# The skip term's sum over heads as two fp32r products instead of one fp32 product

**Trace summary.** The page is one execution under the profiler, slowest core; times in us unless marked ns, Lnnn a source line. Parts: engine busy times, 40 slices in busy tenths (PEclk is TensorE's granted clock), DMA queues, the critical chain, the costliest instruction groups (busy, mean ns, idle before and its releaser), DMA issues.

```text
span 239.9 us, 6310 instructions
## 1 busy us (share of the span) xinstructions
PE 206.6 (86%) x2418; PEld 162.6 (68%) x2418; DVE 170.8 (71%) x306; ACT 126.3 (53%) x276; POOL 154.4 (64%) x187
## 2 busy tenths in 40 slices
PE   7615847597689999999999999999999999999894
PEld 7403425366477786869695969686968796878783
DVE  6689795776897868796878688777967776733331
ACT  3333748537567267646664575558554724443340
POOL 6866876774797757775796579657945754440130
PEclk9755797679999999999999999999999999999999
DMA  6789960604133151615260525221220000000101
GB/s 156 278 284 343 344 230 24 219 4 153 67 102 122 35 186 44 201 27 196 68 216 6 197 68 184 82 68 67 68 94 19 3 0 27 20 3 0 46 0 44
DMA packets 22213, 25.77 MB, mean 107 GB/s; under 512 B 2664, under 2 KB 18088, under 8 KB 22056
## 3 DMA queue, kind: packets, MB, share of 16 engines
q1 hardware_dynamic: 21616, 24.85, 31.6%
q10 hardware_dynamic: 568, 0.53, 0.7%
HBM read 10.69 MB, written 2.10 MB: 53 GB/s over the span
## 4 chain that ended last, share of the span: by engine, by line
PE 58%; DVE 12%; ACT 10%; issue 9%; POOL 9%; ACTq 0%; POOLq 0%; DVEq 0%
PE out_ps L835 13%; PE unit_ps L792 10%; PE unit_ps L794 8%; PE unit_ps L793 8%; PE g_ps L813 7%; PE unit_ps L902 6%; DVE A L654 4%; ACT gate L517 3%; PE out_ps L909 2%; POOL A L372 2%; DVE h L692 2%; POOL h_lo L378 2%; ACT Gs L482 2%; DVE xT_lo L685 2%; PE turn_ps L861 2%
## 5 line engine op out<-in xcount | busy, mean ns | idle before, releaser
L654 DVE TENSOR_TENSOR A<-g_ps,ins 128x1536 f32<-128x1536 f32 x48 | 84.1, 1752 | 21.5 <-PE g_ps L813 21.4
L372 POOL TENSOR_TENSOR A<-Gs,ins 128x512 f32<-128x512 f32 x48 | 61.8, 1288 | 34.7 <-ACT Gs L482 34.7
L792 PE MATMUL unit_ps<-xT_hi,wgu_hi 128*128 128x256 f32 x176 | 53.2, 302 | 4.3 <-DVE xT_lo L685 2.2
L835 PE MATMUL out_ps<-A,cT_wide 128*32 128x128 f32 (+1 forms) x1024 | 52.1, 347 | 0.0
L793 PE MATMUL unit_ps<-xT_lo,wgu_hi 128*128 128x256 f32 x176 | 49.4, 280 | 0.0
L794 PE MATMUL unit_ps<-xT_hi,wgu_lo 128*128 128x256 f32 x176 | 49.3, 280 | 0.0
L813 PE MATMUL g_ps<-c_stk,v_stk 32*128 32x128 f32 (+1 forms) x512 | 29.2, 325 | 17.3 <-DVE A L654 8.9
L378 POOL TENSOR_TENSOR h_lo<-h,h_hi 128x256 fp32r<-128x256 f32 x32 | 24.6, 770 | 27.7 <-ACT h_hi L528 27.7
L692 DVE SCALAR_TENSOR_TENSOR h<-unit_ps,scal,gate 128x256 f32<-128x256 f32 (+1 forms) x48 | 23.2, 484 | 25.5 <-ACT gate L517 25.3
L813 PEld LDWEIGHTS g_ps<-c_stk,v_stk 32*128 32x128 f32 x512 | 20.0, 200 | 31.1 <-DVE A L654 15.8
L482 ACT ACTIVATE Gs<-g_ps 128x512 f32<-128x512 f32 x48 | 28.8, 601 | 23.1 <-PE g_ps L813 22.8
(11 more groups left out here) (67 smaller groups left out, 295.0 us busy)
## 6 DMA issues: line engine op xcount, KB each, us to landing
ins<-packed SPq DMA_DIRECT2D x29, 256.0 KB, 3.3
c_stk<-c_sp SPq DMA_DIRECT2D x48, 128.0 KB, 2.6
v_stk<-v_sp SPq DMA_DIRECT2D x48, 128.0 KB, 2.1
out<-res SPq DMA_DIRECT2D x16, 128.0 KB, 2.5
wgu<-gate_up SPq DMA_DIRECT2D x1, 1408.0 KB, 7.2
wd<-down SPq DMA_DIRECT2D x1, 640.0 KB, 6.7
ins<-packed ACTq DMA_DIRECT2D x2, 256.0 KB, 4.4
ins<-packed SPq DMA_DIRECT2D x2, 128.0 KB, 2.6
```

Of the source, the lines that this page charges most:

```text
L372: nc.gpsimd.tensor_tensor(by_batch(A[:, a_slot(h, w), RG - 1, :], w), by_batch(Gs[:, w, :], w), T(h, w).unsqueeze(1).broadcast_to([P, n, B ...
L654: nc.vector.tensor_tensor(by_batch(A[:, a_slot(h, w), 0:RG - 1, :].rearrange("p r n -> p (r n)"), w), by_batch(g_ps[:, 0:RG - 1, :].rearra ...
L792: nc.tensor.matmul(dest, w_hi, a_hi, start=first, stop=False)
L835: last = nc.tensor.matmul(out_ps[rg * QUAD:(rg + 1) * QUAD, mb * P:L], w_at, A[:, a_slot(h, w), rg, n * width:(n + 1) * width], start=((mb ...
```

**Timings so far.**

- time, median of 3: 241.96 us (240.89 to 242.04)
- the profiled execution: 241.74 us, span 239.9 us
- PE busy: 206.6 us, 86% of the span
- DVE busy: 170.8 us, 71%
- POOL busy: 154.4 us, 64%
- ACT busy: 126.3 us, 53%
- chain that ended last: PE 58%; DVE 12%; ACT 10%; issue 9%; POOL 9%
- L861, the skip product: x32 records for 16 products, median 379 ns each record
- mean granted TensorE clock: 0.943 of full speed

**Reference program.**

```python
v = layernorm(x)                               # x: (16, 128, 256)
# H = 16 tiles, 8 heads i, j in each; c is ctx_2048
kv = v[b,h,i,:] * c[b,h,j,:]                   # all pairs i, j
y = causal_convolution(kv, k[h]) + kv * bias[h,i]
out[b,h,j,:] = sum_i y[i,j] * c[b,h,i,:]
x = x + tanh(g_xattn) * out
x = x + tanh(g_ffn) * down(silu(gate(layernorm(x))) * up(layernorm(x)))
```

**Modification.** After POOL's multiplication into `vbc`, which now has one buffer instead of two, ACT rounds it to fp32r (`vbc_hi`) and POOL subtracts the rounded part (`vbc_lo`). TensorE multiplies `same_b`, now fp32r, with each of the two into the same bank, after waiting for both. In an even stage the subtraction stands behind `h_low(b, 3)`; in the other stages behind the third quarter mask.

```diff
@@ buffers
-        vbc = sb("vbc", [P, 2, L])
+        vbc = sb("vbc", [P, L])
+        vbc_hi = sb("vbc_hi", [P, 2, L], F32R)
+        vbc_lo = sb("vbc_lo", [P, 2, L], F32R)
...
-        same_b = sb("same_b", [P, P])
+        same_b = sb("same_b", [P, P], F32R)
@@ POOL
                 pool.wait_ge(vb_ready, h + 1)
-                if h >= 2:
-                    pool.wait_ge(skip_done, h - 1)
-                nc.gpsimd.tensor_tensor(vbc[:, h % 2, :], vb[:, h % 2, :], c_row(h), ALU.mult).then_inc(vbc_ready, 1)
+                nc.gpsimd.tensor_tensor(vbc[:, :], vb[:, h % 2, :], c_row(h), ALU.mult).then_inc(vbc_ready, 1)
+
+            def skip_terms_low(h):
+                if not is_tile(h):
+                    return
+                pool.wait_ge(vbc_ready, h + 1)
+                pool.wait_ge(vbc_hi_ready, h + 1)
+                nc.gpsimd.tensor_tensor(vbc_lo[:, h % 2, :], vbc[:, :], vbc_hi[:, h % 2, :].bitcast(F32), ALU.subtract
+                                        ).then_inc(vbc_lo_ready, 1)
...
             skip_terms(0)
             zero_stacks(2)
+            skip_terms_low(0)
...
                 if b is not None:
                     h_low(b, 3)
+                    skip_terms_low(k + 1)
                     inverse_std1(k + 3)
                     c_low(k + 3)
                 else:
                     skip_terms(k + 1)
                 mask_quarter(k, 2)
+                if b is None:
+                    skip_terms_low(k + 1)
@@ ACT
+            def skip_terms_high(h):
+                if not is_tile(h):
+                    return
+                act.wait_ge(vbc_ready, h + 1)
+                if h >= 2:
+                    act.wait_ge(skip_done, h - 1)
+                nc.scalar.activation(vbc_hi[:, h % 2, :], vbc[:, :], ACT.Copy).then_inc(vbc_hi_ready, 1)
...
             v_high(1)
             c_high(2)
+            skip_terms_high(0)
             v_high(2)
...
                 if b is not None:
                     c_high(k + 3)
+                    skip_terms_high(k + 1)
                     silu(b, 4)
...
                     take_quarter(k, 2)
+                    skip_terms_high(k + 1)
                     if a is not None:
                         silu(a, 0)
@@ TensorE, sum_skip
-                pe.wait_ge(vbc_ready, h + 1)
+                pe.wait_ge(vbc_hi_ready, h + 1)
+                pe.wait_ge(vbc_lo_ready, h + 1)
...
-                nc.tensor.matmul(turn_ps[:, 0:L], same_b[:, :], vbc[:, h % 2, :], start=True, stop=True
+                nc.tensor.matmul(turn_ps[:, 0:L], same_b[:, :], vbc_hi[:, h % 2, :], start=True, stop=False)
+                nc.tensor.matmul(turn_ps[:, 0:L], same_b[:, :], vbc_lo[:, h % 2, :], start=False, stop=True
                                  ).then_inc(skip_done, 1)
```

More of the change, by code:

```diff
@@ L176, in flamingo @@
         c_hi_ready, c_lo_ready, cT_ready = sem("c_hi_ready"), sem("c_lo_ready"), sem("cT_ready")
-        vb_ready, vbc_ready, skip_done, skip_ready, xs_ready = (
-            sem("vb_ready"), sem("vbc_ready"), sem("skip_done"), sem("skip_ready"), sem("xs_ready"))
+        vb_ready, vbc_ready, vbc_hi_ready, vbc_lo_ready, skip_done, skip_ready, xs_ready = (
+            sem("vb_ready"), sem("vbc_ready"), sem("vbc_hi_ready"), sem("vbc_lo_ready"), sem("skip_done"), sem("skip_ready"), sem("xs_ready"))
         g_done, most_masked, quarter_out, quarter_masked = (
```

**Forecast.** TensorE was taken to bound the even stages from stage 4 on, with the chain mostly through POOL from 20 to 46 us. 241.96 + 1.2 (even stages) + 1.3 (start) gave about 244.5 us, range 241.6 to 246.2.

**After the run.** The edit cost 2.4% of the run time.

The changed kernel takes 247.49 us, the median of four executions (246.54 to 248.49), against 241.68 us before (240.89 to 242.04): 5.8 us more, a ratio of 1.0243 with a 95% interval of 1.0203 to 1.0283. It is slower, as forecast, but by more than twice the forecast 2.5 us, and outside the range of 241.6 to 246.2 us. The profiled execution took 246.56 us against 241.74 us before.

A forecast was written before the change was run, and what follows sets the result against it.

The forecast's parts named there:

- The saving on TensorE: On TensorE the fp32 skip product takes 0.42 us and two fp32r products 0.24 us, so 0.18 us is saved.
- The even stages: TensorE waits 0.35 us for POOL's subtraction; net loss 0.17 to 0.25 us in six stages, 1.0 to 1.5 us together.
- The odd stages: POOL sat idle 1.44 us before h_lo, so its subtraction hides; the product's gain dies too, as next units wait elsewhere.
- The start: Stages 0 to 3: POOL's subtractions and ACT's copy lengthen the chain, stage 2 gives some back; together some 1.3 us.
- ACT's copy: In stage 3 the added ACT copy of about 0.4 us delays the first silu by 0.35 us.
- the give-back of the skip product: In stage 2 the slow-clock skip product gives some time back; no separate size was given.
- The two subtractions on POOL: Between the last mask and rstd, POOL's subtraction puts 0.7 us more on the chain in stages 0 and 1.
- The rival: Low part ready in even stages, waits at the start absorb POOL's work: 240.8 us; faster by over 0.5%, chance 0.12.
- The direction: Whole kernel slower by over 0.5%, chance 0.65; within 0.5%, chance 0.23.

**Why the forecast had the direction right and the size wrong.**

**The main cause.** The sum over heads now stands behind a chain of three engines: POOL multiplies, ACT rounds, POOL subtracts, TensorE sums. While the pipeline fills, up to stage 4, POOL's and ACT's queues have little slack for the added work. With the split in the first five tiles alone (prepared before stage 0 and in stages 0 to 3) the kernel took 247.11 us, 5.4 us over the kernel before; with it in the eleven others alone 242.59 us, 0.9 us over it and not clear of noise.

**What the parts cost.** By medians, starting from 241.7 us: the two fp32r products alone took 239.76 us, a gain of 2.0; with ACT's rounding 242.45 us; with POOL's subtraction too, and nobody waiting for it, 244.68 us; with TensorE waiting for the low part, which is the change, 247.49 us. That is 2.7, 2.2 and 2.8 us for the three steps. The steps are rough, since the middle kernels spread over more than 4 us (239.71 to 244.29 and 242.00 to 246.07). The traces say where they lie. From one fixed instruction of stage 5 to the end these kernels took 158.6 us before, then 157.6, 157.5 and 157.5 us, and 159.5 us with the change. So behind that point the products gain 1.0 us, rounding and subtraction cost nothing and TensorE's wait costs 2.0 us. Ahead of it lie the 2.7 and 2.2 us of the rounding and the subtraction, and about 0.8 us of the wait.

**The saving on TensorE: right.** It was said that an fp32 product costs 0.42 us where two fp32r products cost 0.24 us. In the changed kernel two such products start 0.12 us apart and the next one 0.12 us behind (164.51, 164.63 and 164.75 us). In the kernel with all added work but without the wait, a pair of steady stages took 24.64 us instead of 24.84 us, which agrees with one product's 0.18 us.

**The even stages: right in mechanism, the net loss put too small.** It was said that TensorE would wait about 0.35 us behind the last h_lo subtraction, for a net loss of 0.17 to 0.25 us in six even stages, 1.0 to 1.5 us in all. The low part did end where it was said to, one subtraction behind h_lo, and TensorE's first product started 0.43 us after it could have. The net loss was 0.31 us, in four stages (6, 8, 10 and 12); stages 4 and 14 did not wait, and stages 13 and 14 gave 0.4 us back. In all 0.8 us in the profiled executions, and 0.9 us with the late tiles alone.

**The odd stages: right from stage 5 on.** It was said that both the subtraction and the gain would vanish there. The loss per pair of stages, 0.31 us, is that of the even stage alone. In stage 3 TensorE waited 1.17 us for the low part, without a loss that shows: it had waited there before as well, 1.04 us, behind the sum.

**The start: the step that failed.** It was put at 1.3 us: 0.7 us on POOL's chain in each of stages 0 and 1, 0.35 us from ACT's copy in stage 3, and something back in stage 2 from the slow-clock skip product. Measured, it is 5.4 us with the early tiles alone by medians, and 3.3 us in the profiled execution of the change.

Of those terms ACT's copy came out as said (in stage 3 the kernel was 2.99 us late ahead of it and 3.29 us behind it), and so did the give-back of the skip product (0.4 us). The two subtractions on POOL came, and went again. At the second wave of tile 2 the kernel was late by 1.42 us beyond the 0.64 us of its start; at the third wave, 2.4 us later, by nothing beyond it. Two things took them up: TensorE's mix of 40 products between the two waves had the full clock, 1.51 us where the kernel before took 2.79 us, and POOL, which had sat idle for 1.38 us ahead of the third mask of stage 2, no longer did. It had been said that from 20 to 46 us the chain runs mostly through POOL; before the change it does so up to 36 us, and then it runs on TensorE and DVE. In the trace with the early tiles alone that mix took 2.79 us, and at the next wave, the first of tile 3, the kernel was still 2.4 us late, having been level at the third wave of tile 0. So these 1.4 us were right in size, but whether they last hung on the mix on which the low clock fell, which the forecast did not weigh.

The loss that stays in the change's profiled execution, 3.3 us, was made behind that, in stages 2 to 4, where the sum had ACT's 0.35 us and one even stage's 0.2 us. Three things were not in it:

- The forecast counted the subtraction only in stages 0 and 1. It stands on POOL in stage 2 too, and what follows is moved into a neighbour. Timeline of POOL in the kernel before, then in the changed kernel, stage 2:

```profile
45.64 0.55 POOL L332 TENSOR_TENSOR rstd<-var_eps,minus_half 128x1 f32<-128x1 f32 x1
46.21 2.45 POOL L363 TENSOR_TENSOR xs<-ins,skip 128x256 f32<-128x256 f32 x1
```

```profile
43.92 0.73 POOL L362 TENSOR_TENSOR vbc_lo<-vbc,vbc_hi 128x256 fp32r<-128x256 f32 x1
44.60 0.56 POOL L327 TENSOR_TENSOR rstd<-var_eps,minus_half 128x1 f32<-128x1 f32 x1
46.29 0.73 POOL L348 TENSOR_TENSOR v_sp<-v,v_sp 128x256 fp32r<-128x256 f32 x1 [1.13 <-ACT v_sp L457]
46.98 2.34 POOL L334 TENSOR_TENSOR rstd<-var_eps,minus_half 128x1 f32<-128x1 f32 x1
```

The last rstd took 0.55 us in the kernel before, which had it done at 46.19 us, while DVE's subtraction for the weights had begun at 46.05. Here DVE runs that from 46.64 to 48.90 us, and the rstd beside it takes 2.34 us. TensorE's next wave, late by 0.59 us ahead of this, is late by 1.56 us behind it. With this rstd put ahead of POOL's subtraction for v in stage 2 the kernel took 246.5 us instead of 247.49. The rstd itself need not be hit: with the early tiles alone (247.82 us in the profiled execution) it took 0.55 us, but POOL's operation ahead of it took 2.59 us instead of 0.73.

- TensorE's clock. It was said that the slow-clock product of stage 2 would give time back; it was not said that other products could fall under the low clock instead. Stretches of the changed kernel (us from start; length; busy time of PE, PEld, DVE, ACT and POOL with instructions; granted clock; DMA share; GB/s):

```profile
48.00:52.00 4.00, 3.00 (x26) 1.22 (x18) 2.57 (x2) 2.60 (x7) 2.73 (x3) 0.50 0.20 68
52.00:56.00 4.00, 4.00 (x53) 2.99 (x50) 2.57 (x3) 0.78 (x3) 3.16 (x4) 0.60 0.01 4
68.00:72.00 4.00, 3.17 (x48) 2.31 (x48) 2.58 (x3) 4.00 (x10) 3.24 (x4) 0.60 0.02 4
```

A granted clock of 0.50 is the lower of the two levels, 1.2 GHz; in the same stretches the kernel before was granted 0.69, 1.00 and 1.00 (near 2.4 GHz where 1.00). TensorE had sat idle for 3.50 us before the sum of tile 3 (3.09 us before the change) and twice more ahead of 51.34 us, and one mix of 40 products took 2.79 us in stage 3 and again in stage 4, where the kernel before took 1.51 us. That is 1.28 us each as seen in the timeline, while the mix of stage 2 had given 1.28 us back. Nor is it what the time would fall by. With identity products in the waits up to stage 4 both mixes took 1.51 us, and in that trace the rstd of stage 2 took 0.55 us too; the kernel took 246.48 us, 1.0 us less. TensorE then waited 1.31 us for POOL at the sum of tile 5, and the filling itself had held up the sum of tile 3 by 1.5 us. So a time near 246.5 us needs neither the low clock in these mixes nor the slow rstd.

- The spread. The change has two groups of executions, 246.54 and 246.56 us, and 248.41 and 248.49 us; the profiled one is of the lower. A median of four between them puts 0.9 us on top of what its trace explains. The trace with the early tiles alone is of a slower execution, 247.82 us: level with the kernel before at the third wave of tile 0 (19.89 us in both), it is 6.1 us late at the first wave of tile 5.

**The rival: met in part.** It was said that the time would be 240.8 us if the low part were ready in time in the even stages and the waits at the start absorbed POOL's extra work. The low part was in time in two even stages of six. At the start 1.4 us were absorbed in stage 2 of the profiled execution, but 3.3 us were lost behind it. The kernel without the wait shows what the steady stages would have been, 0.2 us less per pair.

**The direction.** The kernel did become slower, and the part of that which came as forecast is that of the even stages, 0.8 us. The larger part, at the start, came for reasons that the forecast did not give, and that the sign was right there too is luck.

**What stays open.** The three repairs tried at the start, filling the first waits, filling all of them up to stage 4, and taking the rstd ahead of the collision, gave 0.5, 1.0 and 1.0 us of the 5.4 us lost there, by medians. So the runs show that the loss is made in the first five tiles and that it grows with the rounding, the subtraction and the wait, but not how the queues, the collision and the clock share it. What puts one execution in the faster and another in the slower group wasn't isolated either. In ten traces, all but that of the kernel with the rstd ahead, the mix of stage 3 had the low clock when DVE's long subtraction had delayed the rstd or the POOL operation ahead of it, and about full clock when it had delayed an addition that nobody was waiting for; that the one causes the other was not tested.

**What to carry to other kernels.**

Splitting an operand for a cheaper product trades time on TensorE for a hand-over between two other engines; price the hand-over where the pipeline fills, and not only in the steady state: here five tiles of sixteen cost 5.4 us and eleven cost 0.9 us. Measure the product without its preparation before judging it: alone it gained 2.0 us. With the old product in the first five tiles the kernel took 242.59 us, still no faster than before, so that the low part would have to be ready in time in the even stages as well; the two were not tried together. Compare two traces at many points: a loss seen at one instruction can be gone at the next, as 1.4 us were here. A wait removed on one engine is worth only the distance to the next one: two mixes faster by 1.28 us each brought 1.0 us in all.

**What the runs showed of the hardware.**

A POOL operation of 128 numbers, one per partition, took 2.33 to 2.40 us instead of 0.55 us when it lay beside a DVE subtraction of 2.02 to 2.33 us with both inputs in SBUF; when another operation came there the hit was its own: 2.21 to 2.45 us for an addition that takes 0.72 us, 2.59 and 2.60 us for a subtraction that takes 0.73 us. In ten traces the POOL operation that was hit in stage 2 had started after DVE's, by 0.01 to 0.41 us. The Trainium skill, "SBUF — State Buffer", section "Who interferes with whom", says that a DVE instruction with two SBUF inputs contends with a GpSimd instruction that reads SBUF, and that the order of issue decides which of the two is blocked. This case's traces agree: in the changed kernel the rstd, which started second, ended at 49.32 us, 0.4 us after DVE's subtraction, which ended at 48.90 us.

The same program, with nothing changed, took 239.5 us at a mean granted clock of 0.941 or 0.942 and 242.5 us at 0.929 (the products alone). In its trace the low clock falls in the first 10 of 40 slices. The clock does not always tell the executions apart: with the split in the late tiles alone, 241.45 us came at 0.950 and 243.39 us at 0.951.

An execution of one kernel took 1025.52 us where four others took 245.01 to 247.28 us, with TensorE busy for 1002.1 us, and the granted clock in its record was 1.00.
